# Keys and queries projected once and restacked through DRAM, and a router by rank, in the second layer of a two-layer kernel

## The edit

In each run the keys and queries of 256 tokens are projected once, by one matmul each of 256 columns. ScalarE copies them out of PSUM with the bias, rounded (high part), and VectorE subtracts to get the low part. SyncE writes both parts to DRAM and reads them back three times, stacked on the partitions as high, high and low, for groups of 32 channels (4 heads). A feature block is then one matmul for each group of 4 heads, against one block matrix of 256 columns that stacks the high, low and high parts of the random matrix. The router ranks each expert by counting the experts above it, with all pairs compared at once. The projection, ScalarE's copies, VectorE's subtractions (behind `values`) and SyncE's transfers for the next run stand in slot 5; the transpose of queries in slot 6 waits for those subtractions, since both use `ps_c`. The setup of the second layer changes to match, and the store of the results moves into SyncE's order of slots.

```diff
             def comb(r, i):
                 job, kq, t = FEATURES[i]
                 pe.wait_ge(c_read, CJ * r.b + job + BASE)
-                for j in range(2):
-                    cols = slice(512 * j, 512 * j + 512)
-                    product(pe, ps_c[:, cols], tokens(r, t)[1:], (wp_hi[:, kq, cols], wp_lo[:, kq, cols]), stop=False)
-                    last = pe.matmul(ps_c[:, cols], ones[:, :], bp[:, kq, cols], start=False, stop=True)
+                pe.wait_ge(rows_in, 48 * r.b + 48 + BASE)
+                for g in range(4):
+                    last = pe.matmul(ps_c[:, 4 * M * g:4 * M * g + 4 * M], rows[:, g, kq, tiles(t)], stack_p[:, :],
+                                     start=True, stop=True)
                 last.then_inc(c_made, 1)
+            def keys_queries(r):
+                pe.wait_ge(c_read, CJ * r.b - CJ + Q1 + 1 + BASE)
+                for u in range(2):
+                    last = pe.matmul(ps_c[:, N * u:N * u + 2 * P], kqt[:, u, :], curt[:, r.side, 0, 2 * P * r.cyc:2 * P * r.cyc + 2 * P],
+                                     start=True, stop=True)
+                last.then_inc(kq_made, 1)
...
                     if nxt:
                         after(TURN, nxt.b + 1)
                         values(nxt)
+                        keys_queries(nxt)
...
-                    turn_q(run, k // 6)
+                    turn_q(run, k // 6, nxt if k == 6 else None)
 ...
+            def upper_rows(r):
+                act.wait_ge(kq_made, r.b + 1 + BASE)
+                act.wait_ge(hi_out, 16 * r.b + BASE)
+                for u in range(2):
+                    act.activation(kq_hi[:, u, :], ps_c[:, N * u:N * u + 2 * P], ACT.Identity,
+                                   bias=field(core, "qkb")[:, 2 * u:2 * u + 1]).then_inc(kq_upper, 1)
...
+            def lower_rows(r):
+                for u in range(2):
+                    dve.wait_ge(kq_upper, 2 * r.b + u + 1 + BASE)
+                    dve.wait_ge(lo_out, 16 * r.b + BASE)
+                    dve.scalar_tensor_tensor(kq_lo[:, u, :], ps_c[:, N * u:N * u + 2 * P], field(core, "qkb")[:, 2 * u:2 * u + 1],
+                                             kq_hi[:, u, :].bitcast(F32), ALU.add, ALU.subtract).then_inc(kq_read, 1)
 ...
+            def restack(r):
...
+                sp.dma_start(kq_dram[0], kq_hi[:, :, :].rearrange("p a n -> p (a n)").bitcast(F32)).then_inc(hi_out, 16)
...
+                sp.wait_ge(kq_read, 2 * r.b + 2 + BASE)
+                sp.dma_start(kq_dram[1], kq_lo[:, :, :].rearrange("p a n -> p (a n)").bitcast(F32)).then_inc(lo_out, 16)
+                sp.wait_ge(c_made, CJ * r.b - CJ + Q1 + 1 + BASE)
+                for j, (half, out_sem) in enumerate(((0, hi_out), (0, hi_out), (1, lo_out))):
+                    sp.wait_ge(out_sem, 16 * r.b + 16 + BASE)
+                    sp.dma_start(rows[32 * j:32 * j + 32].rearrange("p g a n -> p g (a n)").bitcast(F32),
+                                 kq_dram[half].rearrange("(g p) n -> p g n", p=32)).then_inc(rows_in, 16)
 ...
                 own.link(dve.tensor_tensor(gb[:, :, :], g[:, :, :], wide, ALU.add))
-                best(own, first[:, :, :])
-                own.link(dve.scalar_tensor_tensor(gb[:, :, :], first[:, :, :], -3e38, gb[:, :, :], ALU.mult, ALU.add))
-                best(own, second[:, :, :])
-                own.link(dve.tensor_tensor(eq[:, :, :], first[:, :, :], second[:, :, :], ALU.subtract))
-                own.link(dve.tensor_tensor(gb[:, :, :], g[:, :, :], eq[:, :, :], ALU.mult))
+                own.step(dve.tensor_tensor(above[:, :, :, 0, :], other, this, ALU.is_ge))
+                own.link(dve.tensor_tensor(above[:, :, :, 1, :], other, this, ALU.is_gt))
+                own.link(dve.tensor_tensor(pairs, pairs, mask, ALU.mult))
+                own.link(dve.tensor_reduce(rank[:, :, :], above[:, :, :, :, :].rearrange("p t e s x -> p t e (s x)"), AX.X, ALU.add))
+                own.link(dve.tensor_scalar(chosen[:, :, :], rank[:, :, :], 1.5, 0.5, ALU.is_lt, ALU.mult))
+                own.link(dve.scalar_tensor_tensor(lead[:, :, :], rank[:, :, :], 0.5, chosen[:, :, :], ALU.is_lt, ALU.subtract))
+                own.link(dve.tensor_tensor(gb[:, :, :], g[:, :, :], lead[:, :, :], ALU.mult))
                 dve.tensor_reduce(top[:, :], gb[:, :, :], AX.X, ALU.add).then_inc(tanh_in, 1)
             def routed(r):
-                own.link(dve.tensor_tensor(eq[:, :, :], eq[:, :, :], top[:, :].unsqueeze(2).broadcast_to([P, GROUP, E1]), ALU.mult))
-                dve.tensor_tensor(gb[:, :, :], first[:, :, :], second[:, :, :], ALU.add).then_inc(w_ready, 1)
-                dve.tensor_tensor(gb[:, :, :], gb[:, :, :], eq[:, :, :], ALU.add).then_inc(w_ready, 1)
-                dve.tensor_scalar(w[:, r.side, :, 0:E1], gb[:, :, :], 0.5, None, ALU.mult).then_inc(w_ready, 1)
+                own.link(dve.tensor_tensor(lead[:, :, :], lead[:, :, :], top[:, :].unsqueeze(2).broadcast_to([P, GROUP, E1]), ALU.mult))
+                dve.tensor_tensor(w[:, r.side, :, 0:E1], lead[:, :, :], chosen[:, :, :], ALU.add).then_inc(w_ready, 1)
```

More of the change, by code:

```diff
@@ L1253, in _, with second_block @@
             over_slot_tiles(dve, slot)
-def second_block(nc, core, out_dram, slots_out):
+def second_block(nc, core, out_dram, slots_out, kq_dram):
     with ExitStack() as ctx:
@@ L1280, in second_block @@
         SCALE = 1.0 / math.sqrt(HD)
-        SET_DVE, SET_POOL = 14, 13
+        SET_DVE, SET_POOL = 14, 22
         stats = sb("s_stats", [P, GROUP, 6])
@@ L1307, in second_block @@
         gb = sb("s_gb", [P, GROUP, E1])
-        eq = sb("s_eq", [P, GROUP, E1])
-        first = sb("s_first", [P, GROUP, E1])
-        second = sb("s_second", [P, GROUP, E1])
+        lower_upper = sb("s_lower_upper", [P, E1, 2, E1])
+        above = sb("s_above", [P, GROUP, E1, 2, E1])
+        rank = sb("s_rank", [P, GROUP, E1])
+        chosen = sb("s_chosen", [P, GROUP, E1])
+        lead = sb("s_lead", [P, GROUP, E1])
         top = sb("s_top", [P, GROUP])
@@ L1313, in second_block @@
         wt = sb("s_wt", [8, N])
[L1315 to L1320, removed]
+        wide_p = sb("s_wide_p", [P, 4 * M])
+        stack_p = sb("s_stack_p", [P, 4 * M], F32R)
+        kqt = sb("s_kqt", [P, 2, P])
+        kq_hi = sb("s_kq_hi", [P, 2, 2 * P], F32R)
+        kq_lo = sb("s_kq_lo", [P, 2, 2 * P], F32R)
+        rows = sb("s_rows", [P, 4, 2, 2 * P], F32R)
         v = sb("s_v", [P, 2, 2, C, 32])
@@ L1355, in second_block @@
         share_ready, x_ready = sem("s_share_ready"), sem("s_x_ready")
+        kq_made, kq_upper, kq_read = sem("s_kq_made"), sem("s_kq_upper"), sem("s_kq_read")
+        hi_out, lo_out, rows_in, set_p = sem("s_hi_out"), sem("s_lo_out"), sem("s_rows_in"), sem("s_set_p")
         JOBS = ("TURN", "GATE", "V", "WT", "KVT", "KV", "OT", "O", "AT", "OUT")
@@ L1421, in _ @@
             c.step(pool.memset(v[:, :, :, :, 2 * HD + 1:2 * HD + 2], 1.0))
+            c.link(pool.memset(lower_upper[:, :, :, :], 0.0))
+            for e in range(1, E1):
+                c.step(pool.memset(lower_upper[:, e, 0, 0:e], 1.0))
+                c.step(pool.memset(lower_upper[:, e - 1, 1, e:E1], 1.0))
             c.link(pool.memset(w[:, :, :, :], 0.0))
             c.step(pool.memset(w[:, :, :, E1:E1 + 1], float(NS)))
-            c.link(pool.memset(one_f[:, :], 1.0))
-            c.link(pool.tensor_copy(ones[:, :], one_f[:, :]))
             for to, x in ((slice(0, NS), weights("s_up")), (slice(NS, STEPS), up_w)):
@@ L1515, in _, with store, slot @@
             out = out_dram.rearrange("(t p) d -> p t d", p=P)
-            with sp.Fori(0, GROUPS // 2) as i:
-                for side in range(2):
-                    sp.wait_ge(fin_done, 2 * i + side + 1 + BASE)
-                    carry_wait(core, sp)
-                    sp.dma_start(out[:, bass.ds((2 * i + side) * GROUP, GROUP), :], res[:, side]).then_inc(written, 16)
-                    sp.wait_ge(written, 16 * (2 * i + side) + 16 + BASE)
-                    carry_wait(core, sp)
+            for j in range(3):
+                sp.dma_start(wide_p[32 * j:32 * j + 32, :], field(core, "proj")[0:32, 0:4 * M]).then_inc(set_p, 16)
+            def restack(r):
+                sp.wait_ge(kq_upper, 2 * r.b + 2 + BASE)
+                carry_wait(core, sp)
+                sp.wait_ge(rows_in, 48 * r.b + BASE)
+                carry_wait(core, sp)
+                sp.dma_start(kq_dram[0], kq_hi[:, :, :].rearrange("p a n -> p (a n)").bitcast(F32)).then_inc(hi_out, 16)
+                sp.wait_ge(kq_read, 2 * r.b + 2 + BASE)
+                carry_wait(core, sp)
+                sp.dma_start(kq_dram[1], kq_lo[:, :, :].rearrange("p a n -> p (a n)").bitcast(F32)).then_inc(lo_out, 16)
+                sp.wait_ge(c_made, CJ * r.b - CJ + Q1 + 1 + BASE)
+                carry_wait(core, sp)
+                for j, (half, out_sem) in enumerate(((0, hi_out), (0, hi_out), (1, lo_out))):
+                    sp.wait_ge(out_sem, 16 * r.b + 16 + BASE)
```

(88 more changed lines are left out.)

## What the kernel has to compute

```python
# second layer, attention: 16 heads of 8, 64 random features; x is (4 x 512 tokens) x 128, normalised
def favor_features(data, proj):
    dn = data / math.sqrt(hd)
    norm_sq = 0.5 * jnp.sum(dn * dn, axis=-1, keepdims=True)
    comb = jnp.einsum('bhnd,md->bhnm', dn, proj) - norm_sq
    comb = comb - jnp.max(comb, axis=-1, keepdims=True)
    return jnp.exp(comb) / math.sqrt(m) + EPS
qkv = x @ qkv_w.T + qkv_b
q_p = favor_features(q, projection_matrix)
k_p = favor_features(k, projection_matrix)
kv = jnp.einsum('bhnm,bhnv->bhmv', k_p, v)
out = jnp.einsum('bhnm,bhmv->bhnv', q_p, kv)
...
# second layer, router of each of two cycles: 6 experts, the best 2 of the biased logits
gate = (xf @ router_W[j] + router_b[j]) / TEMP
biased = gate + gate_bias[j]
_, ids = jax.lax.top_k(biased, TOPK)
sel = (ids[:, :, None] == jnp.arange(E)[None, None, :]).any(axis=1)
weights = jax.nn.softmax(jnp.where(sel, gate, -jnp.inf), axis=-1)
```

## Baseline

| what | before |
|---|---|
| median of 3 runs (range) | 2261.19 us (2258.01 to 2262.21) |
| the profiled execution's own time | 2255.16 us |
| its span in the profile | 2253.3 us |
| TensorE matmul busy | 1914.3 us (85%) |
| VectorE busy | 1856.2 us (82%) |
| ScalarE busy | 1125.4 us (50%) |
| GpSimd busy | 588.3 us (26%) |
| VectorE busy in the 40 us from 1440 us | 37.38 us |
| TensorE matmul busy in the same 40 us | 35.54 us |

### One profiled run, no edit

The page is one execution under the profiler, slowest core; times in us unless marked ns, Lnnn a source line. Parts: engine busy times, 40 slices in busy tenths (PEclk is TensorE's granted clock), DMA queues, the critical chain, the costliest instruction groups (busy, mean ns, idle before and its releaser), DMA issues.

```text
span 2253.3 us, 46581 instructions
## 1 busy us (share of the span) xinstructions
PE 1914.3 (85%) x13374; PEld 1442.1 (64%) x13374; DVE 1856.2 (82%) x4658; ACT 1125.4 (50%) x1766; POOL 588.3 (26%) x826
## 2 busy tenths in 40 slices
PE   7123999999999968779989989889899899899897
PEld 7101655665555537657767767777777677777775
DVE  6675888888888844369999999999989989999997
ACT  3001555555555544335655556555555556555564
POOL 3002344444444440040221312212211302213110
PEclk9999999999999989989999999999999999999999
DMA  6002333333333306500000000000000000000000
GB/s 239 15 0 66 106 105 105 100 105 105 105 105 105 103 15 168 154 10 1 10 11 1 15 7 6 10 7 6 10 7 6 15 2 8 14 1 15 6 1 10
DMA packets 111475, 105.95 MB, mean 47 GB/s; under 512 B 12832, under 2 KB 99744, under 8 KB 111056
## 3 DMA queue, kind: packets, MB, share of 16 engines
q1 hardware_dynamic: 107152, 95.38, 14.0%
q0 software_dynamic: 4160, 8.53, 1.3%
HBM read 49.66 MB, written 37.36 MB: 39 GB/s over the span
## 4 chain that ended last, share of the span: by engine, by line
PE 23%; DVE 21%; issue 9%; ACT 3%; DVEq 1%; POOL 0%; ACTq 0%; POOLq 0%
PE s_ps_d L1954 5%; DVE s_acc L1620 5%; DVE s_gh L1599 3%; DVE s_fmax L1635 3%; PE s_ps_c L134 3%; PE s_ps_c L136 2%; PE s_ps_c L1872 2%; PE s_ps_c L135 2%; DVE s_cur L1688 1%; PE s_ps_u L134 1%; DVE s_feat L1637 1%; PE s_ps_u L136 1%; PE s_ps_u L135 1%; PE s_ps_d L1963 1%; ACT s_feat L1758 1%
## 5 line engine op out<-in xcount | busy, mean ns | idle before, releaser
L813 DVE TENSOR_REDUCE a_mx<-a_ps_a 128x2 f32<-128x512 f32 x512 | 328.2, 681 | 74.0 <-PE a_ps_a L975 70.2
L909 ACT ACTIVATE a_ex<-a_ps_s 128x1024 f32<-128x1024 f32 x256 | 261.8, 1023 | 185.7 <-PE a_ps_s L996 182.6
L1954 PEld LDWEIGHTS s_ps_d<-s_down,s_h 128*128 128x128 f32 x2048 | 263.5, 192 | 82.9 <-DVE s_acc L1620 56.8
L1747 ACT ACTIVATE s_h<-s_ps_u,pack 128x512 f32<-128x512 f32 x256 | 176.0, 688 | 279.4 <-PE s_ps_u L136 279.4
L1954 PE MATMUL s_ps_d<-s_down,s_h 128*128 128x128 f32 x2048 | 277.1, 278 | 38.7 <-DVE s_acc L1620 38.7
L1752 ACT ACTIVATE s_th<-s_ps_g,s_half_b 128x512 f32<-128x512 f32 x256 | 174.8, 683 | 167.8 <-PE s_ps_g L136 167.3
L1620 DVE SCALAR_TENSOR_TENSOR s_acc<-s_ps_d,s_w,s_acc 128x128 f32<-128x128 f32 x768 | 214.9, 342 | 0.7 <-PE s_ps_d L1954 0.7
L975 PE MATMUL a_ps_a<-a_kz,a_qs 128*128 128x512 f32 x512 | 187.1, 431 | 23.0 <-DMA a_kz<-a_ks 12.6
L1599 DVE SCALAR_TENSOR_TENSOR s_gh<-s_ps_g,s_gate_b,s_h 128x512 f32<-128x512 f32 x256 | 190.3, 743 | 12.0 <-issue 11.7
L1604 DVE SCALAR_TENSOR_TENSOR s_h<-s_th,s_gh 128x512 f32<-128x512 f32 x256 | 181.7, 710 | 14.8
L1635 DVE TENSOR_REDUCE s_fmax<-s_ps_c 128x16 f32<-128x1024 f32 x128 | 155.9, 1218 | 44.8 <-PE s_ps_c L1872 44.6
(11 more groups left out here) (341 smaller groups left out, 4137.1 us busy)
## 6 DMA issues: line engine op xcount, KB each, us to landing
stack<-a_halves SPq DMA_DIRECT2D x64, 256.0 KB, 2.0
a_kz<-a_ks SPq DMA_DIRECT2D x256, 64.0 KB, 2.1
a_ks<-stack SPq DMA_DIRECT2D x96, 128.0 KB, 2.6
a_qs<-stack SPq DMA_DIRECT2D x96, 128.0 KB, 2.6
slots_in<-n_zero SPq DMA_DIRECT2D x8, 736.0 KB, 7.2
e_xs<-slots_in SPq DMA_DIRECT2D x23, 256.0 KB, 2.8
e_w<-pack_dram SPq DMA_DIRECT2D x46, 128.0 KB, 2.2
slots_out<-e_y SPq DMA_DIRECT2D x23, 256.0 KB, 2.3
```

Source lines behind the costliest of these rows:

```text
L813: dve.tensor_reduce(mx[:, r.par, t, 4 * g + 2 * jp:4 * g + 2 * jp + 2], ps_a[place % 2][:, :].rearrange("p (h k) -> p h k", h=2), AX.X, AL ...
L909: act.activation(ex[:, u % 2], ps_s[u % 2][:, :].rearrange("p (j q) -> p j q", j=4), ACT.Exp).then_inc(exped, 1)
L1747: act.activation(h[:, x % 2], ps_u[:, :], ACT.Identity, bias=step(x)[1]).then_inc(h_ready, 1)
L1954: last = pe.matmul(ps_d[:, tiles(t)], h2[:, x % 2, tiles(t)], down[:, step(x)[4], :], start=(x == 0 and t == 0) or x >= NS, stop=x >= NS, ...
```

## Timing with the edit

Change in run time: -1.6%.

The changed kernel takes 2223.27 us (median of 4 runs, 2222.32 to 2226.12); the kernel before took 2261.70 us beside it. The ratio is 0.9836, with a 95% interval of 0.9819 to 0.9853: 1.6% faster, 38 us between the medians. The profiled executions lie 29 us apart (spans 2253.3 and 2223.9 us); the kernel before took 2254 to 2264 us in all its executions, so the ratios count, and the traces tell where the time sits. The profiled execution of the kernel before (2255.16 us) lies 6.5 us under its median and that of the changed kernel (2226.12 us) 2.9 us above: that is the difference between 29 and 38 us.

A forecast was written before the change was run, and what follows sets the result against it. The prediction took VectorE to set the pace in the second layer. From 2261 us it took 43 for the block's wait, added 4 for new waits and took 3 for setup: about 2219 us, range 2200 to 2242.

The forecast's parts named there:

- the wait for the feature block vanishes: Second layer, 1000 to 2210 us: VectorE's maximum no longer waits for the last feature matmul, saving 43 us.
- of TensorE's work only what VectorE waits for counts: Second layer: VectorE sets the pace; TensorE's work matters only through VectorE's waits, almost all 43.0 us at the feature block.
- VectorE's work sums to nothing: Per run, 19 router instructions lost (4.1 us) equal eleven gained (1.5 and 1.7 us) plus two subtractions (0.9 us).
- new waits cost 4 us: Slot 5: the projection adds about 0.9 us to TensorE; 4 us in all allowed for VectorE's new waits there.
- The strongest way to end slower: Slot 5: VectorE's subtraction waits about 2 us in each of 32 runs, giving about 2282 us; slower given 0.08.
- the setup saves 3 us: Second layer's start: shorter setup and first DRAM round trip roughly cancel, perhaps minus 3 us.

## Looking back

### Why the prediction came out right, and what in it was wrong

**The cause.** The gain of 1.6% is two gains and a price. In ratios to the kernel before:

| kernel | ratio (95% interval) |
|---|---|
| the change | 0.9836 (0.9819 to 0.9853) |
| new features, old router | 1.0040 (1.0027 to 1.0053) |
| old features, new router | 0.9900 (0.9874 to 0.9925) |
| feature matmuls cut to two of 512 columns (low products and bias left out), no projection, old router | 0.9831 (0.9807 to 0.9855) |

A feature block with a quarter of the matmul columns is worth 1.7%, about 38 us, by itself. Projecting, copying, subtracting and restacking, which make it possible with the low parts kept, cost 2.1%, about 47 us: more than it brings. The largest part is 28 us of subtractions on VectorE. The router by rank then takes 2.0% off, about 46 us (44 between the medians), and this leaves the change 1.6% faster. The router alone in the old kernel is worth 1.0%: there the wait for the feature matmuls grew from 43.0 to 52.6 us. The two halves help each other: one relieves TensorE (busy 1107 of 1210 us in the second layer before the change) and the other VectorE (1110 of 1210). The longer wait shows half of this effect, 10 of 20 us; that neither engine had room to let the other run ahead is the likely reason for the rest, and not shown.

**That the wait for the feature block vanishes (43 us).** Right, and shown: 43.0 us before, 2.7 us after, and 0.9 us with the matmuls cut alone. With the block made as long again by twelve more matmuls the wait was 55.4 us and the time 2281.0 us: 52.7 us more waiting and 54.1 us more span in the two traces.

**That of TensorE's work only what VectorE waits for counts.** This step does not hold in the changed kernel as the forecast used it. The same twelve matmuls placed behind the release of the block, where VectorE does not wait for them, still cost 46 us (2269.0 us): TensorE, busy 1106 of 1180 us, came late to what followed, and VectorE waited 26.2 us instead of 6.5 for the copies behind the projection and 11.9 instead of 2.7 for the block. With TensorE that busy, work that nobody waits for delayed the next work that VectorE did wait for.

**That VectorE's work sums to nothing.** Right for its busy time, which fell by 1.4 us from the first maximum to the end, and by rows that held: the 144- and 288-element instructions took 0.30 to 0.31 and 0.45 to 0.46 us (forecast 0.31 and 0.47), the subtractions 0.48 us each (forecast 0.41). But it read zero as unimportant, and it is the difference of two large terms. By the forecast the router gives back 29 us and the subtractions take as much (0.9 us a run each); by the rows, with their gaps, the router gave back 38 us and the subtractions took 28. The runs with one half each show both sides.

**That new waits cost 4 us.** Too small: they cost 20 us. VectorE waits 8.5 us more for the values, 6.5 for the copies, 4.2 for the attended output and 1.3 for the down product. (The 9.4 us for the gate product only take the place of VectorE's own stop at the loop's ends: with the rest of that stop 11.5 us, 11.7 before.) All but the attended output stand behind the six ends of the loop, which the forecast did not look at. There TensorE took 4.2 to 4.7 us from its last waiting transpose over the branch to the first gate product, with the old block and with the new one (6.2 us at one end). The old block filled all but 1.7 to 1.9 us of that; the new one leaves 3.3 to 5.0 us idle, the clock falls to 1.2 GHz, and TensorE's lead over VectorE is gone. That the lead goes does not need the projection: with the matmuls cut alone the wait for the values is there too, 9.8 us. How much of these waits is the lost clock stayed open: with sixteen more matmuls before the branch the clock held at five of six ends, the waits there fell by 7.5 us in the trace, and the repeated time did not move (2222.85 us against 2223.27). The wait for the attended output, about 25 us before a loop's end, was not followed.

The strongest way to end slower, that VectorE's subtraction waits 2 us for the copies in each of 32 runs, did not come: from 1000 to 2180 us it waited 1.1 us at six places, all behind a loop's end. Nor did the round trip through DRAM hold anything up in that stretch: TensorE waited for it once, 6.2 us at the start.

The Trainium skill, page "Runtime: NRT & Kernel Launch", section "Instruction fetch mechanics", says that a taken branch to code outside the window already fetched forces a DMA fetch before execution can go on. The trace agrees that the stop is there and outlasts the work in front of it, and an instruction packet moves at 1323 us, ahead of the gate product at 1324.5; it does not show which engine's packet it was. The Trainium skill, page "TensorE: Matmul & The Clock Gate", section "What's actually happening", says that the throttled clock is the default and that activity releases it; the trace agrees, with a granted clock of 0.50 after the idle stretch and 1.00 again from 1331 us on, after 6 us of matmuls.

**That the setup saves 3 us.** It cost 4 us: VectorE's setup ended 9 us earlier, but the first feature block waited for the first round trip through DRAM, and its maximum began at 997.5 instead of 993.5 us.

**The time.** 2219 us was forecast and 2223 measured. That minus 42 us met minus 38 is partly luck. Of the terms, the waits (4) were off by 16 us, the setup (minus 3) by 7 and the block's wait (minus 43) by 3, all the same way; against them VectorE's work with the gaps in it, which the sum had at nothing, fell by 12 us (1 of busy time, 11 of gaps in the router). Between the two profiled executions these make minus 40 (the block's wait), plus 20 (other waits, net), plus 4 (the start) and minus 12 (VectorE's work with its gaps), so minus 28, and 29 us were measured. The medians are 38 us apart because the profiled execution of the kernel before was 6.5 us faster than its median and that of the changed kernel 2.9 us slower; what makes executions of one kernel differ was not followed.

### What to carry to other kernels

When two engines are both near 90% busy, price a change as a sum of its parts on each engine, and test the parts crosswise: here the half with the bigger idea lost 0.4% alone, the small one gained 1.0% alone, and together they gained 1.6%. A way to save matmuls that adds copies and subtractions on the engine that sets the pace must be charged for every one of these; here they came to 47 us, 28 of them subtractions, more than the 38 us that the shorter block brought. In front of the loop's branch 2.2 us of matmuls cost nothing here: taking 1.5 us of them away left TensorE idle for as long.

### What was not expected of the hardware

From the last waiting transpose before a loop's branch to the first matmul behind it TensorE took 4.2 to 4.7 us at eleven of twelve ends in the two kernels, and 6.2 at one, with 2.2 us of feature matmuls in between or 0.7. In the six other kernels measured it was 4.2 to 4.9 us at thirty ends and 6.1 to 6.4 at six, four of these with the twelve matmuls behind the release; what makes a stop the longer kind was not followed. VectorE's own stop at the same ends was 1.8 to 2.1 us. In the changed kernel, after 3.3 to 5.0 us of idle TensorE, the gate product ran at the lower clock (0.76 to 0.77 us); in the kernel before, after 1.7 to 1.9 us, at full clock (0.47 us). With the twelve matmuls behind the release, one gate product still took 0.47 us after 3.8 us of idle, and the granted clock fell only behind it, to 0.67 and then 0.50.
